# Segment sum in two levels: narrow matmuls in four PSUM quarters, then a moving matmul

## Chip, cores and metric

The kernel runs on one core of one Trainium2 chip. The metric is device microseconds of one execution, from launch to end; shorter is better. The kernel before was run three times, and one further execution was profiled.

## The reference, cut to what matters

A graph layer followed by a mixture-of-experts feed-forward layer, on 6250 nodes of 256 features with 100000 edges sorted by their destination; everything is fp32.

```python
h = layernorm(x)                                       # 6250 x 256
agg = segment_sum(h[src], dst, 6250)                   # edges sorted by dst
deg = segment_sum(ones, dst, 6250)
x1 = x + h @ W_self + (agg / max(deg, 1)) @ W_neigh + b
xn = layernorm(layernorm(x1)) * gamma + beta
logits = xn @ Wr + br                                  # 8 experts, the best 2 are used
y = sum over the 2 chosen e of share_e * (gelu(xn @ W1[e] + b1[e]) @ W2[e] + b2[e])
out = x1 + y                                           # W1[e] 256 x 512, W2[e] 512 x 256
```

## The kernel before, in words

**Data.** The nodes are padded to 49 blocks of 128. The edges are padded to 784 tiles of 128, and four tiles make a group: 196 groups. Edges are taken from the last to the first, so the high node blocks are complete early.

**The sum.** For each edge tile GpSimd gathers 128 rows of 256 features from a table in HBM into `ring` (`gather`, line 690; column 257 is a one, which gives the degree). VectorE makes a one-hot matrix of 128 edges by 128 nodes for each of the four tiles in one instruction of 512 columns (`one_hots`, line 1258): column m of a row is 1 when the edge's target, counted from the group's base node, modulo 128, is m. TensorE multiplies each one-hot by its 128x257 rows and accumulates the four into one PSUM bank, `bank[t % 2]` (`group`, line 965; an fp32 matmul is two weight loads and two matmul instructions, so a group is 8 and 8). VectorE adds the bank into `agg`, masked once for the block in which the window begins and once for the next (`add_sums`, line 1312).

**Slots.** All engines walk the same slots t = 0 to END-1 (`plan` gives END = 210; slots 0 to 195 have a group each). Within a slot each engine has an order written out by hand, and the engines are tied only by semaphores. `plan` gives each piece of work its slot: block steps (BLOCK_STEPS: turn, copy, product, x1, root, normal, ..., list, scatter), tiles of 128 routed rows (TILE_STEPS: turn, copy, hidden, bias, gelu, result, weigh, store, add) and dense units (DENSE_STEPS: all eight experts on a whole block of nodes, for seven of the blocks). Each step has two offsets: the first for the run up to the last lists, the second for late ones. A tile's `result` and `weigh` are at 4 and 5 normally and both at 2 when late; a dense unit's `result` and `sum` are at 2 and 3, late both at 1. The late tiles (42) begin at about slot 142, and the eight units of block 47 lie in slots 175 to 191.

**TensorE's slot** (lines 1106 to 1144): transposes of sums (`turn_sums`) and of rows (`turn_row`, line 953), `hidden` (line 1041, 16 instructions), count, `place`, `router`, `turn_normal`, `product` (lines 994 and 996), results (`early_result` line 1075, `results` line 1067, 8 instructions), and last `group(t)`. `group(t)` waits for the one-hots, the gathered rows and for `added` >= t-1, that is the addition of group t-2, because there are two banks.

**VectorE's slot** (lines 1535 to 1602): `one_hots(t + 2)`, `normal`, the bias on the hidden layer (line 1469), `hand_out` (which twelve times gives out the list of tiles, lines 1404 to 1434), `slots`, `choose`, `x1_sums`, the dense units' sums (lines 1500 and 1504), `weighted` (lines 1478 and 1480), `group_sums(t)` with the addition of group t-1 (line 1312), `degrees`, and merges (lines 1460 and 1461). In slot 3 it also runs `claims()` (lines 1293 to 1303), which counts whatever doesn't fit the planned windows; TensorE adds that up at line 1144 and has to wait for it.

**ScalarE's slot** (lines 887 to 911): PSUM copies (`copy_sums` 822, `copy_row` 860, `copy_normal` 845), GELU (867), square root (827) and small ones. **GpSimd's slot** (lines 726 to 734): `gather(t)` for t from 6 (it waits for `summed` of group t-2, whose ring buffer it takes), scatters of routed rows (698) and fetches for merges (712). **SP** issues weights, rows and stores. After slot 195 follow the last tiles, block 48 as dense work, and the merges that weren't put beside the slots; the merges of blocks 29 to 40 wait in `take_rows` until 81 tiles of expert rows are stored.

**Before slot 0** (to about 46 us) layer norm of all blocks runs, the table is written, and VectorE works out `target`, the base of each group and the masks in passes over 784 columns (lines 1264 to 1287).

Of the kernel before, what the change touches and what calls it, by code (L numbers as in the profile page):

```python
# [15 lines left out]
GT = 4  # L16
GS = 4
ROWS_AHEAD = 2
LC = 7
# [39 lines left out]
def plan(NB, NG, NE):  # L59
# [23 lines left out]
    for n in range(NB):  # L83
        if n == NB - 1:
            first = NG + 1
        else:
            first = max(done_at[n] + 2, AHEAD + math.ceil(FINISH_GAP[0] * min(n, FIRST_LIST + LIST_STEP) + FINISH_GAP[1] * max(n - FIRST_LIST - LIST_STEP, 0)), block_at["turn"][-1] + 3 if n else 0)
# [46 lines left out]
    for tiles, upto in (*claimed, (lists[-1][1] - NE, LAST_CLAIM), (lists[-1][1], NB - 3)):  # L134
        at = max(at, tile_at["add"][tiles - 1] + 4)
        for m in range(len(merges) and merges[-1][0] + 1, upto + 1):
            if m not in DENSE_BLOCKS:
                merges.append((m, tiles, at if tiles < lists[-1][1] - NE and at < NG else None))
                at += 2
# [3 lines left out]
def build(nc, x, src, dst, w_self, w_neigh, b_gnn, gamma, beta, w_r, b_r, w1, b1, w2, b2, out):  # L143
# [44 lines left out]
    with ExitStack() as ctx:  # L188
# [3 lines left out]
        def sem(name):  # L192
# [3 lines left out]
        turned_b, hidden_b, result_b, sums_b, product_b, small_b = bank[2:8]  # L196

# [13 lines left out]
        onehot_flat = onehot[:, :, :, :].rearrange("p a b c -> p (a b c)")  # L211
        sums_again = onehot_flat[:, GT * P:GT * P + D]
# [31 lines left out]
        base_f = in_first[0:1, :]  # L244
        in_second = sb("in_second", [P, NG])
        n_missed = sb("n_missed", [P, 2])
# [62 lines left out]
        first_pass = sb("first_pass", [1, NE])  # L309
# [14 lines left out]
        base_ready, base_bc, miss_sum, miss_bc, miss_ready = (  # L324
            sem(n) for n in ("base_ready", "base_bc", "miss_sum", "miss_bc", "miss_ready"))
        chain = sem("chain")
        gathered = [sem(f"gathered{q}") for q in range(GS)]
        hot_ready, summed, added = (sem(n) for n in ("hot_ready", "summed", "added"))
# [4 lines left out]
        class Pass:  # L333
# [4 lines left out]
            def __init__(self, name, planned):  # L338
# [8 lines left out]
                self.sums_set = one("sums_set")  # L347
# [111 lines left out]
        def slots_at(S, n):  # L459

            return slots_of[:, NB - 1 - n, :] if S.planned else slot_1[:, :]

# [183 lines left out]
        def _(pool):  # L646
# [54 lines left out]
            def take_rows(i):  # L701
# [3 lines left out]
                if k >= STAGE_BUFFERS:  # L705
                    pool.wait_ge(summed, NG)
# [59 lines left out]
        def _(act):  # L766
# [31 lines left out]
            for c in range(LC_N):  # L798
# [14 lines left out]
            raw_normal(2)  # L813
            raw_normal(3)
            for t in range(4, RAW):
                raw_root_of(t)
                raw_normal(t)
# [69 lines left out]
            for t in range(END):  # L887
                for n in blocks_in(t, "copy"):
# [810 lines left out]
```

## Time and profile before

| | |
|---|---|
| three runs, us | 1573.31, 1580.49, 1582.74; median 1580.49 |
| profiled execution, us | 1574.16 |
| its span, first to last instruction, us | 1572.4 |
| TensorE's mean granted clock in it | 0.907 of 2.4 GHz |
| instructions | 22459 |

Names: PE is a TensorE matmul instruction, PEld a weight load of TensorE, DVE is VectorE, ACT ScalarE, POOL GpSimd, SP SyncE; a q behind a name is the engine's sequencer or queue. L965 is line 965 of the kernel before. In a group `x1552` counts instructions; behind the first bar stand their busy time and the mean of one, behind the second the engine's idle time just before them and what ended it. In a timeline, the time in brackets is the engine's idle time before the instruction and what released it; "issue" is a wait whose end the profile does not explain by an event, "remote" and "another core or an unknown queue" are ends that it can put down to nothing. The busy time of PE overlaps: matmuls are pipelined and their ends are modelled.

### The profile page before, as it was taken

The numbers are of one execution on the slowest core, as the hardware profiler recorded it, in microseconds if no ns is written. First come the engines' busy times: TensorE is split into PE (matmuls) and PEld (weight loads), VectorE is DVE, ScalarE is ACT, GpSimd is POOL, SyncE is SP. The second block draws the span as 40 slices with busy tenths as digits, with TensorE's granted clock in tenths as the row PEclk, the third lists the DMA queues.
The fourth block names the chain that finished last, engine by engine and source line by source line (L and its number), as shares of the span: only waits on it lengthen the run. The fifth ranks groups of instructions, "written<-read, shape, count | busy, mean of one in ns | idle before, by whom it ended". The sixth has DMA issues, their size and how long they took to land.

```text
span 1572.4 us, 22459 instructions
## 1 busy us (share of the span) xinstructions
PE 1209.4 (77%) x6492; PEld 1047.1 (67%) x6493; DVE 867.4 (55%) x2814; ACT 425.7 (27%) x803; POOL 941.1 (60%) x1023
## 2 busy tenths in 40 slices
PE   0368888888867888888889887777868786889747
PEld 0257777778756677777678776666657665778637
DVE  6744655656564655556565565643646653544326
ACT  5412322222322332232332332322313211211121
POOL 6735655665666655556655656665665665666642
PEclk9779989999988999899999999978979897999978
DMA  9788876845454465545554555454465557565635
GB/s 337 225 274 252 252 223 201 258 144 185 149 165 135 146 200 164 165 149 177 164 189 145 184 155 166 142 186 121 157 208 166 177 163 209 185 204 183 191 105 169
DMA packets 175355, 289.69 MB, mean 184 GB/s; under 512 B 25600, under 2 KB 105344, under 8 KB 175104
## 3 DMA queue, kind: packets, MB, share of 16 engines
q1 hardware_dynamic: 124288, 156.38, 30.6%
q0 software_dynamic: 45504, 124.36, 26.7%
q10 hardware_dynamic: 5440, 7.47, 1.4%
q8 instruction: 57, 0.93, 0.3%
q14 instruction: 66, 0.54, 0.1%
HBM read 231.43 MB, written 56.68 MB: 183 GB/s over the span
## 4 chain that ended last, share of the span: by engine, by line
PE 34%; issue 17%; another core or an unknown queue 17%; DVE 16%; POOL 11%; DMA 1%; DVEq 1%; SPq 1%; ACT 1%; POOLq 0%; ACTq 0%
PE bank L1041 10%; POOL ring L690 9%; PE bank L965 8%; PE bank L1067 5%; PE bank L1075 5%; DVE agg L1312 3%; DVE heap L1469 2%; DVE onehot L1258 2%; PE bank L953 1%; PE bank L1091 1%; PE bank L994 1%; PE bank L996 1%; POOL expert_rows L698 1%; PE bank L1102 1%
## 5 line engine op out<-in xcount | busy, mean ns | idle before, releaser
L690 POOL DMA_INDIRECT ring<-feature_table,src_sb x760 | 740.6, 975 | 524.0 <-PE bank L965 241.4
L965 PE MATMUL bank<-ring,onehot 128*128 128x257 f32 x1552 | 415.4, 412 | 142.7 <-issue 80.0
L965 PEld LDWEIGHTS bank<-ring,onehot 128*128 128x128 f32 x1552 | 314.4, 207 | 210.6 <-issue 152.0
L1469 DVE TENSOR_TENSOR heap<-bank,b_sb 128x512 f32<-128x512 f32 x145 | 100.0, 690 | 376.4 <-remote 260.4
L1067 PE MATMUL bank<-heap 128*128 x712 | 191.9, 416 | 60.2 <-issue 25.1
L867 ACT ACTIVATE heap<-heap 128x512 f32<-128x512 f32 x145 | 91.4, 630 | 525.5 <-DVE heap L1469 372.2
L1041 PE MATMUL bank<-row_t,heap 128*128 128x128 f32 x1424 | 194.0, 294 | 33.7 <-DVE heap L1469 27.1
L1041 PEld LDWEIGHTS bank<-row_t,heap 128*128 128x128 f32 x1424 | 185.3, 209 | 41.0 <-issue 39.9
L1067 PEld LDWEIGHTS bank<-heap 128*128 128x128 f32 x712 | 141.6, 207 | 84.6 <-issue 65.3
L1312 DVE SCALAR_TENSOR_TENSOR agg<-bank,in_first,agg 128x257 f32 x196 | 94.2, 480 | 104.2 <-PE bank L965 54.0
L1041 PE MATMUL bank<-dst_i,heap 128*128 128x128 f32 x896 | 119.9, 291 | 25.0 <-DVE heap L1469 19.0
L1258 DVE TENSOR_TENSOR onehot<-iota,target 128x512 f32<-128x512 f32 x196 | 134.0, 684 | 6.7 <-issue 3.9
L1041 PEld LDWEIGHTS bank<-dst_i,heap 128*128 128x128 f32 x896 | 115.6, 206 | 31.5 <-issue 29.4
L1075 PE MATMUL bank<-heap 128*128 128x256 f32 x448 | 114.6, 401 | 13.9 <-DVE agg L1504 7.0
L860 ACT ACTIVATE row_t<-bank,gb_sb 128x128 f32<-128x128 f32 x178 | 71.7, 454 | 185.6 <-remote 104.1
L1075 PEld LDWEIGHTS bank<-heap 128*128 128x128 f32 x448 | 85.7, 200 | 26.9 <-issue 16.0
L698 POOL DMA_INDIRECT expert_rows<-rows,slots_of x82 | 82.7, 1009 | 25.0 <-issue 25.0
L1312 DVE SCALAR_TENSOR_TENSOR agg<-bank,in_second,agg 128x257 f32 x196 | 93.1, 475 | 0.0
L845 ACT ACTIVATE normal_t<-bank,gb_sb 128x128 f32<-128x128 f32 x84 | 33.8, 452 | 114.7 <-remote 69.3
L994 PE MATMUL bank<-wn_sb,sums_t 128*128 128x256 f32 x196 | 53.7, 396 | 11.6 <-issue 7.2
L827 ACT ACT_TABLE_LOAD x47 | 60.3, 1283 | 0.8
L867 ACT ACT_TABLE_LOAD x46 | 59.0, 1283 | 0.8
(190 smaller groups left out, 1258.2 us busy)
## 6 DMA issues: line engine op xcount, KB each, us to landing
heap<-in_w SPq DMA_DIRECT2D x145, 512.0 KB
expert_out<-empty_row SPq DMA_DIRECT2D x68, 256.0 KB
ring<-feature_table,src_sb POOLq DMA_INDIRECT x760
row<-expert_rows SPq DMA_DIRECT2D x89, 128.5 KB
xf<-in_x SPq DMA_DIRECT2D x49, 128.0 KB
ff<-feature_table SPq DMA_DIRECT2D x49, 128.0 KB
expert_out<-inside SPq DMA_DIRECT2D x45, 128.0 KB
expert_out<-y_out SPq DMA_DIRECT2D x44, 128.0 KB
```

What stands on the lines that cost most here:

```text
L690: pool.indirect_dma_start(group_row(t, i)[:, 0:D], None, x if t < RAW else table, bass.IndirectOffsetOnAxis(src_sb[:, k:k + 1], 0)).then_i ...
L698: pool.indirect_dma_start(rows_tab, bass.IndirectOffsetOnAxis(slots_at(S, n)[:, c:c + 1], 0), rows[s][:, c, :], None).then_inc(S.scattered ...
L860: last = act.activation(row_t[s][:, k, :], turned_b[:, k * P:(k + 1) * P], ACT.Identity, bias=gb_sb[:, 1, k:k + 1], scale=gb_sb[:, 0, k:k ...
L867: act.activation(hid[s], hid[s], ACT.Gelu).then_inc(S.gelu, 1)
L965: last = pe.matmul(bank[t % 2][:, 0:D + 1], onehot[:, q, i, :], group_row(t, i), start=(i == 0), stop=(i == GT - 1))
L994: pe.matmul(product_b[:, D:2 * D], t[:, k, :], wn_sb[:, k, :], start=(k == 0), stop=(k == DK - 1))
L1041: last = pe.matmul(hidden_b[:, c * P:(c + 1) * P], w1_of[w][:, k, c * P:(c + 1) * P], turned[:, k, :], start=(k == 0), stop=(k == DK - 1))
L1067: last = pe.matmul(result_b[:, 0:D], hid[s][:, k, :], w2_sb[:, k, bass.ds(e, 1), :].rearrange("p o d -> p (o d)"), start=(k == 0), stop=(k ...
L1075: last = pe.matmul(result_b[:, 0:D], hid[unit_of_dense[u] % 2][:, k, :], w2_sb[:, k, u % NE, :], start=(k == 0), stop=(k == HK - 1))
L1258: dve.tensor_tensor(onehot[:, q, :, :], iota[:, :].unsqueeze(1).broadcast_to([P, GT, P]), target[:, g * GT:(g + 1) * GT].unsqueeze(2).broa ...
L1312: last = dve.scalar_tensor_tensor(out=a, in0=bank[t % 2][:, 0:D + 1], scalar=mask[:, g:g + 1], in1=a, op0=ALU.mult, op1=ALU.add)
L1469: dve.tensor_tensor(hid[S.slot(u, 2)], hidden_b[:, :].rearrange("p (k t) -> p k t", k=HK), b1_sb[:, bass.ds(e, 1), :].rearrange("p o k -> ...
```

## The change

The segment sum gets two levels. The four tiles of a group no longer share one window of 128 nodes: each tile has its own base node (the destination of its first edge) and a window of 32 nodes (SPAN). The four matmuls have 32 columns of weights each and write without accumulating into the four quarters of 32 partitions of one bank, `partial_b`. ScalarE copies the bank (128x257) into SBUF, `partial[t % 2]`. A moving matmul, `move(t)`, multiplies it by a second one-hot, `node_hot` (128x128: where each quarter's row belongs among the group's 128 nodes), into `moved_b`, and VectorE adds that as before. VectorE makes both one-hots per group, each of 128 columns.

A group's work goes over three slots: sum in slot t, copy and move in slot t+1, addition in slot t+2. `turn` of a block comes at least three slots after its last group, not two. There is one bank for the partial sums and one for the moved ones, so `group(t)` waits for the copy of t-1, and `move(t-1)`, which stands right before `group(t)` in TensorE's slot, waits for the copy and for the addition of group t-2, which VectorE makes in its slot t.

Beside it: the base of each tile and `place` are worked out from matmuls with one row at the start; `claims()` counts misses by maxima and minima instead of a sum of flags; DENSE_GAP goes from 1.25 to 1.1 slots; the merges of blocks 29 to 40 wait for all tiles but 4, not all but 8; two small parts of the bookkeeping at the last lists are worked out otherwise. Cut to its core:

```diff
+NODE_HOTS = 6
+SPAN = P // GT
-DENSE_GAP = (1.25, 2.3)
+DENSE_GAP = (1.1, 2.3)
+UNCLAIMED = 4
...
-            first = max(done_at[n] + 2, AHEAD + ...
+            first = max(done_at[n] + 3, AHEAD + ...
...
-    for tiles, upto in (*claimed, (lists[-1][1] - NE, LAST_CLAIM), (lists[-1][1], NB - 3)):
+    for tiles, upto in (*claimed, (lists[-1][1] - UNCLAIMED, LAST_CLAIM), (lists[-1][1], NB - 3)):
...
+        partial_b, moved_b = bank[0], bank[1]
+        tile_hot = [onehot_flat[:, q * P:(q + 1) * P].rearrange("p (i m) -> p i m", i=GT) for q in range(GS)]
+        node_hot = [onehot_flat[:, (GS + q) * P:(GS + q + 1) * P] for q in range(NODE_HOTS)]
+        moving = (GS + NODE_HOTS) * P
+        partial = [onehot_flat[:, moving + s * (D + 1):moving + (s + 1) * (D + 1)] for s in range(2)]
...
+        def added_in(t):
+            return min(t + 2, NG)
+        def sums_by(t):
+            return sum(added_in(u) <= t for u in range(NG))
...
# ScalarE
+            def copy_partial(t):
+                act.wait_ge(summed, t + 1)
+                if t >= 2:
+                    act.wait_ge(moved, t - 1)
+                act.copy(partial[t % 2], partial_b[:, 0:D + 1]).then_inc(copied, 1)
...
             for t in range(END):
+                if RAW - 1 <= t <= NG:
+                    copy_partial(t - 1)
                 for n in blocks_in(t, "copy"):
...
# TensorE, group(t)
-                if t >= 2:
-                    pe.wait_ge(added, t - 1)
+                if t >= 1:
+                    pe.wait_ge(copied, t)
                 for i in range(GT):
-                    last = pe.matmul(bank[t % 2][:, 0:D + 1], onehot[:, q, i, :], group_row(t, i),
-                                     start=(i == 0), stop=(i == GT - 1))
+                    last = pe.matmul(partial_b[i * SPAN:(i + 1) * SPAN, 0:D + 1], tile_hot[q][:, i, :], group_row(t, i),
+                                     start=True, stop=True)
                 last.then_inc(summed, 1)
+
+            def move(t):
+                pe.wait_ge(copied, t + 1)
+                if t >= 1:
+                    pe.wait_ge(added, t)
+                pe.matmul(moved_b[:, 0:D + 1], node_hot[t % NODE_HOTS], partial[t % 2], start=True, stop=True).then_inc(moved, 1)
...
             for t in range(END):
+                if t == NG:
+                    move(NG - 1)
...
                     results(main, j)
+                if 1 <= t < NG:
+                    move(t - 1)
                 if t < NG:
                     group(t)
...
# VectorE, one_hots(t)
-                dve.tensor_tensor(onehot[:, q, :, :], iota[:, :].unsqueeze(1).broadcast_to([P, GT, P]),
-                                  target[:, g * GT:(g + 1) * GT].unsqueeze(2).broadcast_to([P, GT, P]),
-                                  ALU.is_equal).then_inc(hot_ready, 1)
+                dve.tensor_tensor(tile_hot[q], iota[:, 0:SPAN].unsqueeze(1).broadcast_to([P, GT, SPAN]),
+                                  target[:, g * GT:(g + 1) * GT].unsqueeze(2).broadcast_to([P, GT, SPAN]), ALU.is_equal)
+                if t >= NODE_HOTS:
+                    dve.wait_ge(moved, t - NODE_HOTS + 1)
+                dve.tensor_scalar(node_hot[t % NODE_HOTS], iota[:, :], place[:, g:g + 1], None, ALU.is_equal).then_inc(hot_ready, 1)
...
# VectorE, claims()
-                link(dve.tensor_scalar(inside[:, :], inside[:, :], -1.0, 1.0, ALU.mult, ALU.add))
-                link(dve.tensor_reduce(n_missed[:, 0:1], inside[:, :], AX.X, ALU.add))
+                link(dve.tensor_tensor(inside[:, :].rearrange("p (g t) -> p g t", t=GT), dst_i[:, :].rearrange("p (g t) -> p g t", t=GT),
+                                       base_i[:, :].unsqueeze(2).broadcast_to([P, NG, GT]), ALU.subtract))
+                dve.tensor_reduce(reached[:, 0:1], target[:, :], AX.X, ALU.max)
+                dve.tensor_reduce(reached[:, 1:2], target[:, :], AX.X, ALU.min)
+                dve.tensor_reduce(reached[:, 2:3], inside[:, :], AX.X, ALU.max)
+                link(dve.tensor_reduce(reached[:, 3:4], inside[:, :], AX.X, ALU.min))
...
# VectorE, add_sums(t, blk)
-                dve.wait_ge(summed, t + 1)
+                dve.wait_ge(moved, t + 1)
...
-                    last = dve.scalar_tensor_tensor(out=a, in0=bank[t % 2][:, 0:D + 1], scalar=mask[:, g:g + 1],
+                    last = dve.scalar_tensor_tensor(out=a, in0=moved_b[:, 0:D + 1], scalar=mask[:, g:g + 1],
...
# VectorE, group_sums(t)
-                add_sums(t - 1, window_of.pop(t - 1))
+                add_sums(t - 2, window_of.pop(t - 2))
```

## Rows read from the trace of the kernel before

**Rows 1.** The page: totals by engine, and the chain that ended last by engine.

```profile
span 1572.4 us, 22459 instructions
PE 1209.4 (77%) x6492; PEld 1047.1 (67%) x6493; DVE 867.4 (55%) x2814; ACT 425.7 (27%) x803; POOL 941.1 (60%) x1023
...
PE 34%; issue 17%; another core or an unknown queue 17%; DVE 16%; POOL 11%; DMA 1%; DVEq 1%; SPq 1%; ACT 1%; POOLq 0%; ACTq 0%
```

**Rows 2.** Windows by stage, and one undisturbed slot; columns in the first row.

```profile
core 0: us, PE busy (x) PEld busy (x) DVE busy (x) ACT busy (x) POOL busy (x), PEclk, DMA share, GB/s
84.00:1094.00 1010.00, 823.64 (x4460) 714.63 (x4459) 573.10 (x1862) 287.84 (x529) 606.50 (x620) 0.92 0.58 182
1094.00:1498.00 404.00, 318.10 (x1721) 275.26 (x1720) 202.55 (x601) 84.07 (x166) 252.39 (x259) 0.91 0.58 181
...
1437.39:1442.87 5.48, 5.48 (x36) 5.00 (x35) 2.18 (x5) 0.82 (x3) 4.14 (x5) 1.00 0.70 230
```

**Rows 3.** Groups by line, shapes apart: out<-in xcount | busy us, mean ns | idle before, releasers.

```profile
L690 POOL DMA_INDIRECT ring<-feature_table,src_sb x760 | 740.6, 975 | 524.0 <-PE bank L965 241.4 <-issue 186.5 <-remote 93.8
...
L1258 DVE TENSOR_TENSOR onehot<-iota,target 128x512 f32<-128x512 f32 x196 | 134.0, 684 | 6.7 <-issue 3.9 <-DVE xf L1329 1.7
...
L822 ACT COPY sums_t<-bank 128x512 f32<-128x512 f32 x49 | 28.1, 574 | 78.6 <-PE bank L953 43.5 <-remote 25.9 <-issue 9.2
...
L1369 DVE TENSOR_TENSOR choice<-iota,top_f 128x16 f32<-128x16 f32 x49 | 8.7, 178 | 1.7
```

**Rows 4.** Timeline of TensorE: start us, us, engine, line, operation, count.

```profile
716.69 0.60 PE L965 MATMUL bank<-ring,onehot 128*128 128x257 f32 x2
...
1442.87 1.90 PE L965 MATMUL bank<-ring,onehot 128*128 128x257 f32 x8
```

**Rows 5.** Timeline around a one-column matmul (L1028).

```profile
716.29 0.09 PEld L1028 LDWEIGHTS bank<-placed_so_far,ones 128*1 128x1 f32 x2 [0.15 <-issue]
716.29 0.20 PE L1028 MATMUL bank<-placed_so_far,ones 128*1 128x8 f32 x2
716.41 0.44 PE L953 MATMUL bank<-ident,rows 128*128 128x128 f32 x2
```

**Rows 6.** Timeline of two slots before 1094 us: group and additions; then a hand_out.

```profile
703.55 0.47 DVE L1312 SCALAR_TENSOR_TENSOR agg<-bank,in_second,agg 128x257 f32 x1
...
706.89 1.99 PE L965 MATMUL bank<-ring,onehot 128*128 128x257 f32 x8
...
720.79 0.14 DVE L1404 CAST full_i<-bank 1x8 int32<-1x8 f32 x1
...
725.05 1.92 PE L965 MATMUL bank<-ring,onehot 128*128 128x257 f32 x8
...
727.28 0.48 DVE L1312 SCALAR_TENSOR_TENSOR agg<-bank,in_second,agg 128x257 f32 x1
```

**Rows 7.** Timeline of slots 144, 189 and 195: group, weighing, second addition.

```profile
1094.27 1.90 PE L965 MATMUL bank<-ring,onehot 128*128 128x257 f32 x8
...
1095.80 0.48 DVE L1312 SCALAR_TENSOR_TENSOR agg<-bank,in_second,agg 128x257 f32 x1
...
1454.67 1.98 PE L965 MATMUL bank<-ring,onehot 128*128 128x257 f32 x8
...
1454.92 0.42 DVE L1478 TENSOR_TENSOR y_out<-bank,b_sb 128x256 f32<-128x256 f32 x1 [1.11 <-PE bank L1067]
...
1456.28 0.47 DVE L1312 SCALAR_TENSOR_TENSOR agg<-bank,in_second,agg 128x257 f32 x1
...
1491.39 3.77 PE L965 MATMUL bank<-ring,onehot 128*128 128x257 f32 x8 [5.00 <-DVE agg L1312]
...
1497.20 0.48 DVE L1312 SCALAR_TENSOR_TENSOR agg<-bank,in_second,agg 128x257 f32 x1
```

**Rows 8.** Timeline of claims() and of what TensorE waited for.

```profile
68.77 0.97 DVE L1294 TENSOR_REDUCE n_missed<-inside 128x1 f32<-128x784 f32 x1
...
75.71 0.19 PE L1144 MATMUL bank<-ones,n_missed 128*1 128x1 f32 x2 [7.92 <-issue]
```

More of the change, by code:

```diff
@@ L137, in plan @@
             if m not in DENSE_BLOCKS:
-                merges.append((m, tiles, at if tiles < lists[-1][1] - NE and at < NG else None))
+                merges.append((m, tiles, at if tiles <= lists[-2][1] and at < NG else None))
                 at += 2
@@ L243, in build @@
         in_first = sb("in_first", [P, NG])
-        base_f = in_first[0:1, :]
         in_second = sb("in_second", [P, NG])
+        place_i = in_second[:, :].bitcast(I32)
+        place = onehot_flat[:, moving + 2 * (D + 1):moving + 2 * (D + 1) + NG]
+        in_span = sb("in_span", [P, 1])
+        reached = sb("reached", [P, 4])
+        tile_base = target[0:1, :]
         n_missed = sb("n_missed", [P, 2])
@@ L705, in take_rows @@
                 if k >= STAGE_BUFFERS:
-                    pool.wait_ge(summed, NG)
+                    pool.wait_ge(moved, NG)
                 else:
@@ L812, in _ @@
             raw_root_of(3)
[L813 to L817, printed above, removed]
+            for t in range(RAW - 2):
+                raw_normal(t + 2)
+                copy_partial(t)
+                if t + 4 < RAW:
+                    raw_root_of(t + 4)
             def copy_sums(S, n):
@@ L947, in _ @@
             pe.wait_ge(base_ready, 1)
-            pe.matmul(product_b[:, 0:NG], ones[0:1, :], base_f, start=True, stop=True).then_inc(base_bc, 1)
+            pe.matmul(product_b[:, 0:NT // 2], ones[0:1, :], tile_base[:, 0:NT // 2], start=True, stop=True)
+            pe.matmul(sums_b[:, 0:NT // 2], ones[0:1, :], tile_base[:, NT // 2:NT], start=True, stop=True)
+            of_group = tile_base.rearrange("o (g i) -> o g i", i=GT)
+            for i in range(GT):
+                last = pe.matmul(hidden_b[i * SPAN:(i + 1) * SPAN, 0:NG], ones[0:1, 0:SPAN], of_group[:, :, i], start=True, stop=True)
+            last.then_inc(ramp_products, 1)
             pe.wait_ge(ring_ones, 1 + 2 * (RAW - GS))
@@ L1143, in _ @@
                     pe.wait_ge(miss_sum, 1)
-                    pe.matmul(small_b[0:1, 0:1], n_missed[:, 0:1], ones[:, 0:1], start=True, stop=True).then_inc(miss_bc, 1)
+                    pe.matmul(small_b[0:1, 2 * D - 1:2 * D], n_missed[:, 0:1], ones[:, 0:1], start=True, stop=True).then_inc(ramp_products, 1)
             pe.wait_ge(miss_ready, 1)
@@ L1279, in _ @@
+            link(last)
             one_hots(0)
@@ L1536, in _ @@
                 if t == NG:
-                    group_sums(t)
-                if t < NG:
-                    if t % GS == 0:
-                        g = NG - 1 - t
-                        windows = load_values(mybir.EngineType.DVE, block_i[0:1, g - GS + 1:g + 1], NB - 1, **unchecked)
-                        for i in range(GS):
-                            window_of[t + i] = windows[GS - 1 - i]
+                    group_sums(NG)
+                if t >= 2 and (t - 2) % GS == 0 and t - 2 < NG:
+                    g = NG - 1 - (t - 2)
+                    windows = load_values(mybir.EngineType.DVE, block_i[0:1, g - GS + 1:g + 1], NB - 1, **unchecked)
+                    for i in range(GS):
+                        window_of[t - 2 + i] = windows[GS - 1 - i]
+                if t < NG:
                     if t + 2 < RAW:
```

79 lines of the change are left out of this document (45 added, 34 removed).

## The prediction

> **What bounds the kernel now.** I read the page's totals and its chain first, then the windows by stage, the groups by line, and last the timeline of single slots. The totals [rows 1] show no engine full: TensorE 77%, GpSimd 60%, VectorE 55%. The chain gives TensorE 34%, and 34% to "issue" and "unknown" together: pauses whose releaser the trace doesn't show. The windows [rows 2] split the run: the start to 84 us, slots 6 to 143 (84 to 1094 us, 7.3 us each), slots 144 to 195 (404 us, 7.8 us each), and 75 us of tail. In both long stages TensorE is 79 to 82% busy at a mean clock of 0.91 to 0.92 of 2.4 GHz. In an undisturbed slot it is full: 5.48 us with 5.48 us busy, at full clock [rows 2]. GpSimd's gathers take (740.6+186.5)/760 = 1.22 us each with their issue, 4.9 us for a slot's four, and with the merges' and scatters' two or so more up to 6.9 us; still it waits 241 us for L965 [rows 3]. So TensorE's order of work, with VectorE's answers to it, sets the slot; GpSimd is the floor beneath.
>
> **Edit 1, the group on TensorE.** Eight group instructions span 1.90 us, two span 0.60 [rows 4], so they start (1.90-0.60)/6 = 0.217 us apart: 8 x 0.217 = 1.73 us of the engine per group. The change has the same eight, as four pairs, each pair in its own quarter, plus the moving matmul with two, 0.43 us. How far the quarters run side by side the trace doesn't show. Upper end: not at all, 8 x 0.217 = 1.73. Lower end: all four beside each other, 2 x 0.217 = 0.43. I take the middle: the second instruction of a pair must follow its first in the same quarter, and only the next quarter's first can run beside it, so five lengths, 5 x 0.217 = 1.08. The nearest row, the one-column matmuls at L1028 [rows 5], shows a pair of narrow ones done within 0.20 us and full-width work starting 0.12 us after their start; I put 0.05 us on each of two changes of shape. Sum: 1.08+0.43+0.10-1.73 = -0.12 us per group; ends -0.77 and +0.53. Narrow weight loads (two in 0.09 us there, one full-width load 0.2) hide behind the streams. Over 138 slots, of which TensorE fills about 85%, -14 us; ends -90 and +62.
>
> The quarters get a page's view too. The Trainium skill, "TensorE: Matmul & The Clock Gate", Part 3, reports 2.38 times for three column tiles and 3.07 for four row tiles, yet all matmuls start in program order. An estimate from that page would be 1.73/3.07 = 0.56 us per group; in-order pairs speak for less. Against the change stands "TensorEngine Tiling (Array Packing)", Tiling Modes: changing mode drains the array. The trace agrees only weakly, with 0.12 us behind L1028.
>
> **Edit 2, the wait before the moving matmul.** move(t-1) stands in TensorE's slot t between the results and group(t), and waits for add_sums(t-2), which VectorE now makes at the end of its slot t. Before, group(t) waited only for an addition of VectorE's slot t-1. Behind the new wait stand group(t), the row turns and hidden matmuls of slot t+1, and so ScalarE's copy and GpSimd's next gather. Its price is how long after the group's present start the slot's additions end. In slots 6 to 143 they mostly end before: at 706.89 the group starts, the slot's additions were over at 704.02 [rows 6], 2.9 us early. A hand_out, one of twelve, begins at 720.79 ahead of a slot's additions, which end at 727.76; the group had started at 725.05, so they are 2.7 late. Pairing all slots so in the timeline, 30 of 138 are late, together 62 us. Part would be made up by TensorE's idle time: 20 us, ends 0 and 62.
>
> From slot 144 on nearly every slot has a late tile or a dense unit of block 47, whose result and "weigh" or "sum" fall into the same slot. Then VectorE waits for the results, weighs for 0.9 us, adds for 0.9 us, and only then may the moving matmul start. With the group's start at 1094.27 the additions end at 1096.28, with 1454.67 at 1456.75, and in the last slot with 1491.39 at 1497.68 [rows 7]. So at least 2.0 us come in series where the 1.73 us of group hid them. In the timeline 50 of these 52 slots are late, median 3.7 us; I use the floor of 2.0, the rest being pauses that are in the span already. 22 slots are under 6.3 us long, with TensorE full: each pays 2.0-0.12 = 1.9, 42 us. The 30 longer slots hold idle time already: 0.8 each, 24 us. Sum +66 us. Ends: 22 x 1.3 less 30 x 0.7 = +8, and 52 x 2.5 = +130.
>
> **The other edits.** ScalarE's copy: under the 512-column copy's 0.57 us [rows 3], say 0.5, so 0.5 x 196 = 98 us on an engine 27% busy. It stands at the top of ScalarE's slot, behind the previous gelu and root, and has the slot's other matmuls (some 3.5 us) before move needs it; cost nothing. If that cover were gone, at worst 0.5 us a slot. VectorE's one-hots: 0.68 us for 512 columns becomes two instructions of 128 columns, each between 0.18 (16 columns) and 0.68 [rows 3]; by a straight line 0.3 each, 0.6 in all, no gain. At the start the preamble loses four passes over 784 columns and gains half-width ones, about -2 us; claims() gains five passes of 0.97 and four small ones and loses 1.5, +4 us, and TensorE already waits for it, 7.9 us [rows 8]. The end gains a copy and a move in series before the last addition, about 1 us, and the merges of blocks 29 to 40 wait for 85 tiles, not 81, 0 to 3 us. Dense gap and the turns one slot later: worked through the planner, the plan has 210 slots either way. Together +5 us, ends -3 and +12. Instructions: two matmuls and two loads more per group, 784 on 12985; no term of its own.
>
> **The sum.** The execution lasted 1574.2 us with a span of 1572.4, 6 us below the median of 1580.5; the sum starts from 1574: -14+20+66+5 = +77, so 1651 us. A measurement of this kernel tells about 1% (16 us) from no change.
>
> **The rivals.** (a) The quarters run wholly side by side, the late wait stays. Each group is 0.65 to 0.7 us cheaper: 138 x 0.7 x 0.85 = -82; waits 30; late 22 x 1.3 + 30 x 0.65 = 48; others 5: 1575 us. For it speaks that pairs touch disjoint quarters and banks; against it that a quarter's second instruction blocks the line. (b) Faster: as (a), and the late wait falls into pauses that are there anyway. Late slots average 7.8 us against 5.5 when full, and VectorE's long idle pieces are "remote"; the wait then costs +8, early ones 10: 1574-82+10+8+5 = 1515 us. It decides from a group under 0.6 us on. Against it stand the 22 full slots. (c) The quarters don't overlap: +62 early, late 22 x 2.55 + 30 x 1.27 = 94, waits 20, others 5: 1755 us. (d) The wait for ScalarE's copy replaces all others; it needs ScalarE 3.5 us late, and it is idle 73% of the time: within (c)'s price, chance small.
>
> **How the numbers follow.** Forecast 0.43, (a) 0.22, (b) 0.20, (c) with (d) 0.15. The forecast's own range is 1605 to 1700, from 0 to 62 early and 30 to 100 late. The 80% range, 1525 to 1735, leaves out the lower half of (b) and most of (c). Faster by over 1%: all of (b) and a quarter of (a), 0.26. Within 1%: half of (a) and the forecast's lower tail, 0.13. Slower: the rest, 0.61.
>
> **What would show it.** In the changed profile: group starts as pairs 0.2 us apart with overlapping quarters (five lengths), or all within 0.45 us (a, b), or eight lengths (c). The wait list should have the moving matmul behind the additions, little before 1100 us and 2 us a slot behind; late slots at least 7 us even when undisturbed. ScalarE near 520 us busy without a wait on it. The forecast is wrong if the late full slots stay under 6 us, or if TensorE's wait before the moving matmul is short of 50 us in all.

## The result and the profile after

The kernel after takes 1676.3 us (median of 10 runs, 1673.7 to 1679.2), the kernel before 1579.4 on the same chip (10 runs, 1573.3 to 1594.6): a ratio of 1.061, 95% interval 1.058 to 1.064. It is 97 us slower.

The page of the kernel after: totals by engine, the granted clock in 40 slices, and the chain by engine, to hold against [rows 1].

```profile
span 1670.5 us, 24055 instructions
...
PE 1163.4 (70%) x6894; PEld 881.2 (53%) x6895; DVE 832.5 (50%) x3022; ACT 486.1 (29%) x998; POOL 922.7 (55%) x1023
...
PEclk9978998999878998987999888778687877899969
...
PE 35%; issue 18%; another core or an unknown queue 15%; DVE 14%; POOL 12%; ACT 3%; DMA 2%; DVEq 1%; SPq 0%; POOLq 0%; ACTq 0%
```

Every engine but ScalarE is busy for less time than before, in a span 98 us longer. TensorE has 46 us less work on record, at a lower mean granted clock: 0.864 of 2.4 GHz, from 0.907. Its idle time grew from 363 to 507 us. So what made the kernel longer is waiting.

The windows of the kernel after, for the two stages and one undisturbed late slot, to hold against [rows 2].

```profile
85.00:1094.00 1009.00, 777.66 (x4713) 593.91 (x4714) 545.46 (x1991) 324.73 (x659) 591.26 (x617) 0.87 0.59 182
1106.00:1593.00 487.00, 313.97 (x1808) 233.96 (x1808) 190.79 (x643) 103.86 (x219) 245.47 (x258) 0.83 0.48 150
1494.70:1501.99 7.29, 5.13 (x39) 3.86 (x38) 2.82 (x7) 1.81 (x4) 3.78 (x4) 1.00 0.49 157
```

The second stage lasts 487 us from the group of slot 144 to that of slot 195; before, from group to group, it took 397. In the first, the clock is 0.87 where it was 0.92. The single slot is the clearest row of this case: 7.29 us at full clock with TensorE busy for 5.13, where such a slot took 5.48 and was full [rows 2].

The table gives, from the timeline of each profiled execution, when the groups of slots 6, 144 and 195 start (us). All kernels of this study are in it.

| kernel | ratio to before (95%) | clock | slot 6 | slot 144 | slot 195 | span |
|---|---|---|---|---|---|---|
| before | 1 | 0.907 | 83.5 | 1094.3 | 1491.4 | 1572.4 |
| after | 1.061 (1.058 to 1.064) | 0.864 | 87.7 | 1105.5 | 1592.7 | 1670.5 |
| add_first | 1.029 (1.020 to 1.037) | 0.881 | 87.7 | 1105.8 | 1511.8 | 1592.0 |
| before_wait | 1.085 (1.076 to 1.094) | 0.894 | 87.7 | 1095.5 | 1593.0 | 1674.5 |
| before_twice | 1.063 (1.056 to 1.070) | 0.965 | 86.3 | 1152.0 | 1564.9 | 1641.7 |
| after_twice | 1.089 (1.080 to 1.097) | 0.891 | 91.3 | 1111.0 | 1597.4 | 1672.2 |
| copy_behind | 1.049 (1.044 to 1.054) | 0.881 | 87.2 | 1073.0 | 1543.3 | 1618.4 |
| add_first_copy_behind | 1.009 (1.005 to 1.012) | 0.886 | 87.4 | 1084.4 | 1482.8 | 1560.1 |
| add_first_group_first | 1.014 (1.008 to 1.020) | 0.894 | 88.9 | 1098.6 | 1485.8 | 1567.9 |
| all_three | 1.004 (1.000 to 1.007) | 0.890 | 88.6 | 1085.2 | 1472.9 | 1548.9 |
| before_add_first | 1.016 (1.011 to 1.021) | 0.904 | 82.9 | 1115.6 | 1515.3 | 1598.2 |
| before_wait_add_first | 1.041 (1.034 to 1.048) | 0.895 | 89.0 | 1133.1 | 1564.2 | 1648.7 |
| all_three_twice | 1.009 (1.006 to 1.013) | 0.908 | 85.2 | 1109.5 | 1514.5 | 1592.5 |
| add_front | 1.057 (1.051 to 1.063) | 0.877 | 88.6 | 1193.4 | 1585.9 | 1660.3 |

Four kernels at a time ran on one chip. The kernel before took a median of 1554 us beside the first four experiments, 1554 beside the next four and 1575 beside the last four, so the verdicts go by ratios. Where a stage's length is set against the kernel before on a chip at 1554 us, before is scaled by 1554/1579 = 0.984: 995 us for slots 6 to 143 and 391 for slots 144 to 195. Per cent in what follows, where two kernels are compared, are hundredths of the time of the kernel before. On one chip the executions of the kernel before differ by up to 1.6% (1538.5 to 1562.8 us), and each stage's length is from a single execution: differences of 10 to 15 us in the long stage tell nothing by themselves.

From before to after, both on the chip at 1579 us: the start is 4 us longer, slots 6 to 143 (the early stage) take 1017.9 against 1010.8 (+7), slots 144 to 195 (the late stage) take 487.1 against 397.1 (+90), and the tail is 3 shorter.

Groups by line of the kernel after, shapes apart, to hold against [rows 3].

```profile
L710 POOL DMA_INDIRECT ring<-feature_table,src_sb x760 | 724.6, 953 | 635.9 <-PE bank L998 395.0 <-issue 182.5 <-remote 55.8
L998 PE MATMUL bank<-ring,onehot 128*32 128x257 f32 x1552 | 156.1, 453 | 75.2 <-issue 75.1
L1006 PE MATMUL bank<-onehot 128*128 128x257 f32 x392 | 148.7, 466 | 239.7 <-DVE agg L1368 165.8 <-issue 54.8 <-ACT onehot L833 18.3
L833 ACT COPY onehot<-bank 128x257 f32<-128x257 f32 x196 | 73.2, 374 | 912.5 <-PE bank L998 677.0 <-remote 209.0 <-issue 26.6
L1306 DVE TENSOR_SCALAR onehot<-iota,onehot 128x128 f32<-128x128 f32 x196 | 56.2, 287 | 0.0
L1302 DVE TENSOR_TENSOR onehot<-iota,target 128x128 f32<-128x128 f32 x196 | 55.8, 285 | 25.3 <-PE bank L998 9.1 <-remote 7.0 <-issue 4.9
```

The moving matmul (L1006) waits 166 us for VectorE's additions, the largest wait of TensorE that has a name. GpSimd, whose gathers take nearly the same time (953 ns each, before 975), waits 395 us for the groups instead of 241.

The timeline of the undisturbed late slot, weight loads left out, to hold against [rows 4, 7]: start us, us, engine, line.

```profile
1494.69 0.64 PE L998 MATMUL bank<-ring,onehot 128*32 128x257 f32 x8
...
1495.27 0.44 PE L986 MATMUL bank<-ident,row 128*128 128x128 f32 x2
...
1497.33 1.89 PE L1107 MATMUL bank<-heap 128*128 x8
...
1499.46 0.42 DVE L1535 TENSOR_TENSOR inside<-bank,b_sb 128x256 f32<-128x256 f32 x1 [1.17 <-PE bank L1107]
1499.92 0.53 DVE L1537 TENSOR_SCALAR inside<-inside,row 128x256 f32<-128x256 f32 x1
1500.37 0.47 DVE L1368 SCALAR_TENSOR_TENSOR agg<-bank,in_first,agg 128x257 f32 x1
1500.76 0.47 DVE L1368 SCALAR_TENSOR_TENSOR agg<-bank,in_second,agg 128x257 f32 x1
...
1501.38 0.67 PE L1006 MATMUL bank<-onehot 128*128 128x257 f32 x2 [2.16 <-issue]
...
1501.98 0.42 PE L998 MATMUL bank<-ring,onehot 128*32 128x257 f32 x4
```

Two things stand in it. First, the series that the prediction named: results end at 1499.22, weighing, two additions, and only at 1501.38 the moving matmul, 2.16 us in which TensorE does nothing. Second, the group. One instruction of a pair lasts 0.38 to 0.40 us from start to end; four span 0.42 and eight 0.64. So four instructions start within 0.04 us of each other, and the eight within 0.26. The trace does not name the quarter of an instruction; that the first four are one from each quarter is the reading that fits two rounds of four. The moving matmul and the group hold the engine from 1501.38 to 1501.98 (0.60) and, in the slot ahead, from 1494.69 to 1495.27 (0.58): 1.18 us together.

### The profile page after: what moved, and what is told of

Same layout as the page of the kernel before. It is cut to its first block, busy times and chain, and to the rows that moved or that the text cites. A ratio compares the mean times of both kernels' runs of the same rounds, so it can differ in the third digit from the quotient of the medians.

```text
span 1670.5 us, 24055 instructions
## 1 busy us (share of the span) xinstructions
PE 1163.4 (70%) x6894; PEld 881.2 (53%) x6895; DVE 832.5 (50%) x3022; ACT 486.1 (29%) x998; POOL 922.7 (55%) x1023
## 4 chain that ended last, share of the span: by engine, by line
PE 35%; issue 18%; another core or an unknown queue 15%; DVE 14%; POOL 12%; ACT 3%; DMA 2%; DVEq 1%; SPq 0%; POOLq 0%; ACTq 0%
PE bank L1081 12%; POOL ring L710 10%; PE bank L1107 5%; PE bank L998 4%; PE bank L1006 4%; PE bank L1115 3%; DVE agg L1368 3%; PE bank L986 3%; DVE heap L1526 2%; PE bank L1036 1%; PE bank L1034 1%; POOL expert_rows L718 1%; DMA heap<-in_x 1%; POOL agg L700 1%
## 5 line engine op out<-in xcount | busy, mean ns | idle before, releaser
L710 POOL DMA_INDIRECT ring<-feature_table,src_sb x760 | 724.6, 953 | 635.9 <-PE bank L998 395.0
L833 ACT COPY onehot<-bank 128x257 f32<-128x257 f32 x196 | 73.2, 374 | 912.5 <-PE bank L998 677.0
L1006 PE MATMUL bank<-onehot 128*128 128x257 f32 x392 | 148.7, 466 | 239.7 <-DVE agg L1368 165.8
L1081 PE MATMUL bank<-row_t,heap 128*128 128x128 f32 x1424 | 227.7, 327 | 13.3 <-DVE heap L1526 10.7
L1081 PEld LDWEIGHTS bank<-row_t,heap 128*128 128x128 f32 x1424 | 218.3, 242 | 27.1 <-issue 27.1
L1006 PEld LDWEIGHTS bank<-onehot 128*128 128x128 f32 x392 | 77.7, 222 | 278.5 <-issue 233.5
L998 PE MATMUL bank<-ring,onehot 128*32 128x257 f32 x1552 | 156.1, 453 | 75.2 <-issue 75.1
L1107 PE MATMUL bank<-heap 128*128 x712 | 185.9, 407 | 31.3 <-DVE y_out L1535 15.4
L998 PEld LDWEIGHTS bank<-ring,onehot 128*32 128x32 f32 x1552 | 35.8, 116 | 160.7 <-issue 154.3
L1302 DVE TENSOR_TENSOR onehot<-iota,target 128x128 f32<-128x128 f32 x196 | 55.8, 285 | 25.3 <-PE bank L998 9.1
```

Source lines behind the costliest of these rows:

```text
L710: pool.indirect_dma_start(group_row(t, i)[:, 0:D], None, x if t < RAW else table, bass.IndirectOffsetOnAxis(src_sb[:, k:k + 1], 0)).then_i ...
L833: act.copy(partial[t % 2], partial_b[:, 0:D + 1]).then_inc(copied, 1)
L998: last = pe.matmul(partial_b[i * SPAN:(i + 1) * SPAN, 0:D + 1], tile_hot[q][:, i, :], group_row(t, i), start=True, stop=True)
L1006: pe.matmul(moved_b[:, 0:D + 1], node_hot[t % NODE_HOTS], partial[t % 2], start=True, stop=True).then_inc(moved, 1)
L1081: last = pe.matmul(hidden_b[:, c * P:(c + 1) * P], w1_of[w][:, k, c * P:(c + 1) * P], turned[:, k, :], start=(k == 0), stop=(k == DK - 1))
L1107: last = pe.matmul(result_b[:, 0:D], hid[s][:, k, :], w2_sb[:, k, bass.ds(e, 1), :].rearrange("p o d -> p (o d)"), start=(k == 0), stop=(k ...
```

## The experiments

**Where the late stage's 90 us went: add_first.** The addition goes ahead of the weighing in VectorE's slot.

```diff
+                if 2 <= t < NG:
+                    group_sums(t)
                 for e in dense_in(t):
                     dense_bias(e)
...
                 for j in tiles_in(t, "weigh"):
                     weighted(main, j, of_tile.pop(j))
-                if 2 <= t < NG:
-                    group_sums(t)
```

(The waits that keep it in order with the early sums and normals of the last blocks go with it.)

> The kernel after with VectorE's addition of group t-2 moved from the end of its slot t to ahead of the x1 sums, the early dense sums and the weighing, for t from 2 to 195 (same data, same results). Theory A (the late stage loses its 90 us because the moving matmul waits for an addition that stands behind a weighing, which itself waits for the result matmuls): the wait of the moving matmul for VectorE falls from 166 us to under 60, slots 144 to 195 get back 60 to 90 us, and the time is 1590 to 1615 us. Rival B (the late stage is longer for another reason: the lower clock, ScalarE's copy, or the changed order of merges): the wait moves elsewhere and the time stays within 1650 to 1680 us.

Measured: 1593.8 us, a ratio of 1.029 to before, so 3.2 per cent (about 51 us, 95% within some 14) less than after. Slots 144 to 195 take 406.0 us, slots 6 to 143 1018.1. The timeline of two late slots of add_first:

```profile
1481.40 0.64 PE L998 MATMUL bank<-ring,onehot 128*32 128x257 f32 x8
...
1485.73 0.48 DVE L1368 SCALAR_TENSOR_TENSOR agg<-bank,in_first,agg 128x257 f32 x1
1486.12 0.48 DVE L1368 SCALAR_TENSOR_TENSOR agg<-bank,in_second,agg 128x257 f32 x1
...
1486.74 0.67 PE L1006 MATMUL bank<-onehot 128*128 128x257 f32 x2 [0.81 <-DVE agg L1368]
...
1487.35 0.64 PE L998 MATMUL bank<-ring,onehot 128*32 128x257 f32 x8
...
1488.12 0.42 DVE L1535 TENSOR_TENSOR y_out<-bank,b_sb 128x256 f32<-128x256 f32 x1 [1.52 <-remote]
```

The additions now end before the weighing begins, the moving matmul idles 0.81 us, and the slot is 5.95 us long instead of 7.29. Theory A holds for the late stage, which got back 73 us (406 against 479, the 487 of after scaled). The whole kernel got back 51 us where A expected 61 to 86: the early stage is 16 us longer than after's scaled 1002, and the wait for the additions stayed at 110.8 us in all, not under 60.

**The wait alone: before_wait.** In the kernel before, and nothing else:

```diff
-                if t >= 2:
-                    pe.wait_ge(added, t - 1)
+                if t >= 1:
+                    pe.wait_ge(added, t)
```

> The kernel before with one wait made tighter: group t of TensorE waits for the addition of group t-1 (VectorE's slot t, behind the weighing) in place of that of group t-2. No other edit; same results. Theory A: the wait alone, without narrow matmuls and ScalarE's copy, costs what the late stage lost, +80 to +110 us, nearly all of it in slots 144 to 195, so 1660 to 1690 us. Rival B (the wait is cheap, the three-slot spread or the clock costs the time): under +30 us, so below 1610 us.

Measured: 1680.4 us, a ratio of 1.085, about +130 us. Slots 144 to 195 take 497.6 us against a scaled 391, slots 6 to 143 1007.7 against 995. The waits and one late slot of before_wait:

```profile
PE bank L965 <- DVE agg L1312: 154.4, 53, 11.6
```

```profile
1542.92 1.98 PE L965 MATMUL bank<-ring,onehot 128*128 128x257 f32 x8 [1.81 <-issue]
1544.73 0.38 PE L953 MATMUL bank<-ident,row 128*128 128x128 f32 x2
...
1548.87 0.42 DVE L1478 TENSOR_TENSOR y_out<-bank,b_sb 128x256 f32<-128x256 f32 x1 [1.17 <-PE bank L1067]
1549.33 0.35 DVE L1480 TENSOR_SCALAR y_out<-y_out,row 128x256 f32<-128x256 f32 x1
1549.61 0.49 DVE L1312 SCALAR_TENSOR_TENSOR agg<-bank,in_first,agg 128x257 f32 x1
1550.02 0.47 DVE L1312 SCALAR_TENSOR_TENSOR agg<-bank,in_second,agg 128x257 f32 x1
...
1550.64 0.67 PE L965 MATMUL bank<-ring,onehot 128*128 128x257 f32 x2 [2.01 <-issue]
```

It is the same series as in the kernel after, with wide matmuls and no copy, in a slot of 7.72 us. One wait, 107 us in the late stage and some 13 in the early one, costs more than the whole change. So the rest of the change, taken together, is a gain: with the same wait, after is 2.4 per cent (interval some 1.4 to 3.3) faster than before_wait. Theory A names the cause; its price, 80 to 110 us, was too low by some 20.

**What TensorE's work is worth: before_twice and after_twice.** Each group's four matmuls are issued twice, the second time from a cleared bank.

```diff
-                for i in range(GT):
+                for i in [*range(GT), *range(GT)]:
```

> The kernel before with each group's four matmuls issued twice (the second time from a cleared bank, so that the results are the same): 4 x 0.217 = 0.87 us more TensorE work a group. Theory C (TensorE's work is what sets the slots before 144, so what a group saves or costs there counts nearly whole): slots 6 to 143 get 138 x 0.87 = 120 us longer, the whole 150 to 180 us, 1730 to 1760 us. Rival D (another chain sets those slots and a shorter group is lost in waits): under +90 us in all, under +45 us in slots 6 to 143.

Measured: 1645.0 us, a ratio of 1.063: +99 us on the scale of 1579. The added work is twice what the expectation says. Four fp32 matmuls are eight instructions, not four, so a group holds TensorE for 3.48 us, from its start to the next instruction, instead of 1.74. First a group of before, then one of before_twice:

```profile
1437.39 1.90 PE L965 MATMUL bank<-ring,onehot 128*128 128x257 f32 x8
1439.13 0.38 PE L953 MATMUL bank<-ident,row 128*128 128x128 f32 x2
```

```profile
707.80 3.64 PE L965 MATMUL bank<-ring,onehot 128*128 128x257 f32 x16
711.28 0.38 PE L953 MATMUL bank<-ident,row 128*128 128x128 f32 x2
```

That is 1.74 us more for each group, 341 us in all and 240 in slots 6 to 143. A microsecond of added work costs 99/341 = 0.29 us. The windows of before_twice by stage:

```profile
86.00:1152.00 1066.00, 1003.80 (x5572) 888.95 (x5571) 576.77 (x1862) 291.10 (x529) 605.42 (x620) 0.98 0.54 172
1152.00:1565.00 413.00, 379.21 (x2116) 337.11 (x2115) 202.20 (x600) 84.35 (x166) 244.89 (x254) 0.98 0.56 175
```

TensorE is 92 to 94% busy here and the granted clock rose to 0.98 in both stages, from 0.91 to 0.92. Slots 6 to 143 are 71 us longer than before's scaled 995, for 240 us of work: 0.30 us for each. The windows say where the rest went: from before [rows 2] to here TensorE's busy time in the early stage rose by 180 us and its idle time fell from 186 to 62, so 124 us filled pauses, and some 60 us were taken back by instructions that got shorter at the higher clock. Theory C, by which the work counts whole, is out. D's bounds, under 90 us in all and under 45 in that stage, were passed, but they were set for half the work; for the work that was added, D is the nearer one.

> The kernel after with each group's four narrow matmuls issued twice (each quarter written again from clear, same results). If quarters run side by side, a group gets 2 x 0.217 = 0.43 us longer, 85 us over 196 groups; if they don't, 4 x 0.217 = 0.87 us, 170 us. Theory C (TensorE's work counts whole before slot 144): +50 to +60 us there at 0.43 us each. Rival D (other waits take what TensorE's group gives or costs there): under +25 us in slots 6 to 143.

Measured: 1683.1 us, a ratio of 1.089, 2.8 per cent over after (some 1.9 to 3.6), 44 us. Here the added work is what was expected for quarters side by side: a group holds the engine 1.01 us in this kernel, 0.43 more than in after, 85 us in all. So 0.5 us for each. The stage of slots 6 to 143 takes 1019.6 us where after, scaled, would take 1002: 18 us for 60, within D's bound of 25; again 0.3 us for each. The clock rose here too, 0.864 to 0.891. A group of after_twice and the instruction behind it:

```profile
1489.71 1.07 PE L998 MATMUL bank<-ring,onehot 128*32 128x257 f32 x16
1490.72 0.44 PE L986 MATMUL bank<-ident,row 128*128 128x128 f32 x2
```

**ScalarE's copy in the way: copy_behind.**

```diff
-                if RAW - 1 <= t <= NG:
+                if t == NG:
                     copy_partial(t - 1)
                 for n in blocks_in(t, "copy"):
...
                 for j in tiles_in(t, "copy"):
                     copy_row(main, j)
+                if RAW - 1 <= t < NG:
+                    copy_partial(t - 1)
```

The reason for trying it is a pair of views: the waits of TensorE for ScalarE in 85 to 1094 us, first of after,

```profile
PEld bank L986 <- ACT normal_t L871: 37.4, 13, 5.6
PE bank L986 <- ACT normal_t L871: 30.8, 13, 5.1
PE bank L986 <- ACT row_t L886: 18.9, 9, 3.6
...
PE bank L986 <- ACT dst_i L871: 9.8, 4, 5.0
...
PE bank L986 <- ACT sums_t L848: 2.9, 2, 1.9
```

and then of copy_behind, in the same window:

```profile
PEld bank L988 <- ACT normal_t L871: 9.6, 3, 5.0
PE bank L988 <- ACT normal_t L871: 8.3, 3, 4.5
...
PE bank L988 <- ACT row_t L886: 2.0, 1, 2.0
...
PE bank L988 <- ACT dst_i L871: 0.4, 1, 0.4
```

> The kernel after with ScalarE's copy of the four quarters moved within its slot t from ahead of the copies of sums, normals and rows to behind them (and still ahead of the gelus); same results. Theory E (the copy, first in ScalarE's slot, waits for the group at the end of TensorE's slot t-1 and holds back the copies behind it, for which TensorE's transposes then wait: 62 us of TensorE's waits in 85 to 1094 us, 12 us before): those waits fall under 25 us, ScalarE's wait on the group falls, and slots 6 to 143 get 15 to 50 us shorter; 1625 to 1660 us. Rival F (these waits were slack that something else takes up, as when group_twice cost nothing): the waits go and the stage stays within 10 us, 1665 to 1680 us.

Measured: 1626.7 us, a ratio of 1.049, 1.2 per cent less than after (some 0.6 to 1.8), 19 us. Slots 6 to 143 take 985.8 us against a scaled 1002. TensorE's transposes waited 62 us for ScalarE's copies and wait 11 now; 19 us come back in all, 16 in this stage. Theory E holds at its lower end, which the scatter of single executions does not tell from F's 10 us in the stage; the whole time, 19 us (some 10 to 29), and the waits that went speak for E. The copy takes only 0.37 us, but it stood first in its slot and waits for the group at the end of TensorE's slot before; the copies behind it, of normals and rows that were ready long before, waited with it, and TensorE's next transposes for them.

**Both, and the group first.**

> Both moves: VectorE's addition ahead of the x1 sums and the weighing, ScalarE's copy behind its other copies. Theory E: both gains add, 1545 to 1580 us on the scale on which before is 1572 (a ratio of 0.98 to 1.01). Rival F: as the first move alone, a ratio of 1.02 to 1.035.

Measured: 1565.8 us, a ratio of 1.009, 2.0 per cent (some 1.1 to 2.9) less than add_first. This is within theory E: the two gains add.

```diff
-                if 1 <= t < NG:
-                    move(t - 1)
                 if t < NG:
                     group(t)
+                if 1 <= t < NG:
+                    move(t - 1)
```

> The addition ahead of the weighing, and in TensorE's slot t group t ahead of the moving matmul of group t-1. Theory G (with the addition first, 111 us of the moving matmul's waits for VectorE remain, and a group in front of it fills 0.6 us of each): 15 to 40 us less than with the addition first alone, a ratio of 1.00 to 1.02. Rival H (the addition sets the slot's end whatever stands before the move, or the later move delays the next addition): within 10 us of it, 1.02 to 1.035.

Measured: 1571.1 us, a ratio of 1.014, 1.5 per cent less than add_first (some 0.5 to 2.5), as theory G says. That the group fills part of the moving matmul's wait is theory G's reading; this run shows the gain alone.

> All three moves in one kernel: the addition ahead of the weighing, ScalarE's copy behind its other copies, group t ahead of the moving matmul of t-1. If the three gains add: a ratio of 0.96 to 0.99 to before. If a lower TensorE clock takes back what the waits give (0.864 in after, 0.907 in before, 0.965 with the groups issued twice): 0.99 to 1.02.

Measured: 1560.3 us against 1554.2 for before, a ratio of 1.004. Its stages take 996.6 and 387.7 us, those of before, scaled, 995 and 391. The second expectation's range holds the time, but its reason, the clock, is not needed: the three gains as measured, 3.2, 1.2 and 1.5 per cent, add up to a ratio of 1.061-0.059 = 1.002, so the first expectation's 0.96 to 0.99 was not what their sum gives. The chain of all_three by engine:

```profile
PE 27%; issue 22%; POOL 22%; DVE 16%; another core or an unknown queue 10%; DMA 2%; DVEq 1%; SPq 0%; POOLq 0%; ACT 0%; ACTq 0%
```

GpSimd has 22% of it, against 11% in before [rows 1] and 12% in after: with TensorE's waits for the additions down from 166 us to 45, the gathers come forward.

**Four checks of the reasons.**

> The kernel before with only VectorE's addition (of group t-1) moved ahead of the x1 sums, the early dense sums and the weighing; same results. Theory A: before has its additions off the path (TensorE waits only for the one of group t-2), so the move gains nothing and may cost by delaying the weighing: a ratio of 0.995 to 1.01. Rival I (part of what the moved addition gave back in the kernel after is a gain that any kernel gets): a ratio under 0.99; then the narrow matmuls lose against before by so much more.

Measured: 1599.2 us, a ratio of 1.016, worse than either theory said. Slots 6 to 143 take 1032.7 us against 1010.8. So an addition ahead of the x1 sums and the weighing is not free. In before, where TensorE waits for it only a slot later, it brings nothing back.

> The kernel before with the tighter wait (group t waits for the addition of group t-1) and the addition moved ahead of the weighing; same results. Theory A: the tight wait costs 8.5 per cent only because the addition stands behind the weighing; ahead of it, it costs 0 to 3 per cent (a ratio of 1.00 to 1.03; 0.03 is what the kernel after has left in the same place). Rival B (the tight wait costs wherever the addition stands): a ratio of 1.06 to 1.09.

Measured: 1644.2 us, a ratio of 1.041, between the two theories. The place of the addition takes 4.4 of the tight wait's 8.5 per cent. The late stage takes 431 us, 31 more than before_add_first, where the wait behind the weighing cost 107; but the early stage pays, 1044 us.

> The kernel all_three with each group's four narrow matmuls issued twice (same results): 0.43 us more TensorE work a group, 85 us over the kernel. If the clock's answer to TensorE's idle time is worth as much as the work (0.864 to 0.891 in the kernel after, which then took the same time), the time stays within 1 per cent of all_three, with a clock of 0.91 to 0.93. If all_three is bound by TensorE's work, +40 to +80 us: 1.025 to 1.05 of all_three.

Measured: 1589.4 us, a ratio of 1.009, 0.5 per cent over all_three (some 0.1 to 1.0, on another chip), so about 9 us for 85 us of work. The clock is 0.908, up from 0.890. So TensorE's work in a group counts for little by now, 0.1 us for each.

> The kernel all_three with the addition moved further to the front of VectorE's slot, ahead of the biases of the hidden layer too. If the addition is still what the moving matmul waits for late in all_three: 5 to 20 us less. If the gelu's and the result's chain sets the slots, the bias behind two additions of 0.5 us each and their wait costs 0.5 to 1 us in many slots: 10 to 60 us more.

Measured: 1664.3 us, a ratio of 1.057, 5.3 per cent over all_three, beyond what even the second theory gave. The waits of add_front:

```profile
ACT heap L893 <- DVE heap L1528: 167.6, 103, 7.1
...
PE bank L1083 <- DVE heap L1528: 124.3, 67, 7.4
```

In all_three the first stands at 55.2 us in 41 waits and the second at 18.1 in 15. The hidden layer's bias behind the additions holds back the gelu, and the bank that the bias frees holds back TensorE's hidden matmuls. The place of the addition matters in both directions: too late costs the late stage some 70 us (after against add_first), too early costs the early stage some 95 (1104.7 against 1010, all_three's 996.6 on the scale of that chip).

## Why the prediction was right or wrong

**Direction, size and chief cause: right.** It said 1651 us and slower, through the wait before the moving matmul in the late stage. Measured are 1676, within its own range of 1605 to 1700. That the number is so near is in part luck. It had named the length of the group as what separates it from rivals (a) and (b), and there the rivals were right: with the measured saving of 0.63 us a group and its own 85%, its sum would have been 1574-74+20+66+5 = 1591 us, 85 too low. That error, and what a saved microsecond is worth, cancelled in part. And it said that rival (b), 1515 us, "decides from a group under 0.6 us on": the group is 0.58 us, and the kernel is slower all the same.

**Edit 1, the group: the term of -0.12 us was mis-sized.** It measured 1.18 us for group and move, behind a pause, against 1.81 from the group to the next instruction in before_wait, behind a pause too (1542.92 to 1544.73 in its timeline), so -0.63. The failed step is "the second instruction of a pair must follow its first in the same quarter, and only the next quarter's first can run beside it": the starts come in two rounds of four, read above as the first instructions of all four quarters beside each other and then the four second ones. That was the premise of rivals (a) and (b). The matmuls' busy time in slots 6 to 143 says the same: 295.0 us for the group in before, 109.1+1.1+97.9 = 208.1 us for group and move in after. The estimate from the Trainium skill, "TensorE: Matmul & The Clock Gate", Part 3, was 0.56 us for the group; the trace has 0.58. The two changes of shape were too low at 0.10: the move takes 0.60 us where its two instructions are 0.43, 0.17 more. In the group the last start is at 0.26 us, one more step of 0.217 would end at 0.48, and the group holds the engine for 0.58, 0.10 more. Together that is some 0.27. By the Trainium skill, "TensorEngine Tiling (Array Packing)", Tiling Modes, the array drains at a change of mode; a pause at either end of the group agrees with that, but part of the 0.17 may belong to the idle time ahead of the move, as a wide group takes 1.81 us behind a pause and 1.74 otherwise.

**Why rival (a)'s 1575 us did not come with its premise.** It valued 0.7 us a group at 85%, 82 us. Saved were 138 x 0.63 = 87 us of TensorE's work, and the stage got 7 us longer. What the experiments put in the way of it:

- work on TensorE counts for about 0.3 in this stage, not 0.85: 71 us for 240 in before_twice, 18 for 60 in after_twice. If work taken away counts as work added does, the 87 us are worth some 26;
- ScalarE's copy ahead of its other copies: 16 us in this stage, 19 in all;
- the tight wait in the early slots: 13 us in before_wait (forecast 20).

That leaves an expected loss of some 3 us against a measured loss of 7. Each of these terms is a difference of single executions that scatter by 10 us and more, so the sum shows that nothing large is missing and no more.

**Edit 2, the late wait: mechanism right, both terms too small.** For full slots the forecast was +1.9 us; the undisturbed slot measured 7.29-5.48 = +1.81. Slot by slot, from the starts of the groups in both timelines, the 22 slots that were under 6.3 us in before grew by 57 us together, not 42: the middle one by 1.9, as forecast, but six of them by 3 to 10. The other 29 grew by 34 us, 1.2 each, where the prediction took 0.8 for 30, 24 us, on the ground that their idle time would hide the rest. So +90, not +66. In before_wait, with the wait alone, the same slots grew by 62 and 38 us (unscaled). What made the six so long is not shown.

**The other edits.** "The copy at no cost" failed. Its length was overestimated (0.37 us, not 0.5; ScalarE 486 us busy, not 520), and its place was overlooked: the step counted what the copy needs and what needs the copy, not what is queued behind it. The one-hots measured 0.29+0.29 = 0.57 us for 0.6. Start and tail together came to +1, for +5. DENSE_GAP, the later `turn`, the merges and `claims()` were not run one by one; they are within the 2.4 per cent by which after beats before_wait and the +1 of start and tail.

**The tell-tales.** Right: the moving matmul behind the additions, 166 us in all with 35 up to 1094 us, and late slots of 7 us or nearly so: 41 of 51 last at least 7, seven 6.8 to 7.0, and three are shorter. Of the 22 that were under 6.3 us, two stay under 6. Wrong: the start spacing (all eight within 0.45 us, as (a) and (b) had it), and ScalarE without a wait on it.

## What to carry to other kernels

When a buffer is made single and a wait moves one slot closer, look at what stands ahead of the releasing instruction on its own engine: here an addition of 0.9 us stood behind a weighing that waits for the last matmul of the slot, and this cost more than the whole change saved. When an in-order engine gets a new small instruction that waits, count what is queued behind it; 0.37 us of copy cost 19. And ask what a saved microsecond is worth before summing: issue the work twice and see, and count in the trace what was added, since four fp32 matmuls were eight instructions here. A microsecond of added work cost 0.29 us in before, 0.5 in after and 0.1 in all_three, on an engine that is busy for 70 to 77% of the span.

## What the runs showed of the hardware

In all four pairs of kernels that differ in TensorE's work, its mean granted clock moved so as to damp the effect: 0.864 in after (busy for 70% of the span), 0.907 in before (77%), 0.965 in before_twice (89%). Within the narrow kernels it went from 0.864 to 0.891 and from 0.890 to 0.908 when the groups were issued twice. Instructions that the edit doesn't touch changed with it: the hidden matmuls on row tiles, from 85 to 1094 us, have a mean of 290 ns in before at 0.92, 316 in after at 0.87, and 275 in before_twice in the same window. This is a part of why added work counts by less than a third, and not the larger one: of 240 us in before_twice some 60 were taken back so, and 124 filled pauses. No run held the clock still, so this split is worked out from the windows and not tested.

Also unexpected: four fp32 matmuls with 32 columns of weights in four partition quarters of one bank appear as eight instructions, of which four start within 0.04 us and all within 0.26. They hold the engine 0.58 us where the eight instructions of four wide ones hold it 1.74, and 1.81 behind a pause.
